# A sandwich transformer layer on eight cores: the last layernorm's rows go onto the residual by accumulating DMA

**Profile.** One profiled execution on the slowest core, in us unless ns is written; L12 is line 12 of the kernel. 1 busy time (PEld: TensorE's weight loads), 2 busy tenths in 40 slices (PEclk: granted clock), 3 DMA queues, 4 the chain that ended last, 5 costly groups with the idle time before them and its releaser, 6 DMA issues.

```text
span 1784.2 us, 30046 instructions; the slowest of 8 cores (1778.5 to 1784.2 us)
## 1 busy us (share of the span) xinstructions
PE 1668.7 (94%) x12133; PEld 1145.8 (64%) x12192; DVE 567.4 (32%) x1263; ACT 358.0 (20%) x579; POOL 128.8 (7%) x247
## 2 busy tenths in 40 slices
PE   3889899999997999999999999999999999999993
PEld 2556666666665444566666666666666788888883
DVE  4355555555556566311111111111111011111145
ACT  3334333333334222211111111111111000000013
POOL 1000000000001000000000000000001011111100
PEclk9999999999998999999999999999999999999997
DMA  9342323324215233633344434334446144444558
GB/s 243 69 83 46 72 51 66 55 48 79 53 37 107 95 142 142 146 62 61 69 72 72 71 65 67 62 68 71 72 71 115 22 71 72 69 74 69 117 150 259
DMA packets 43744, 153.24 MB, mean 86 GB/s; under 512 B 4880, under 2 KB 5920, under 8 KB 38992
## 3 DMA queue, kind: packets, MB, share of 16 engines
q0 software_dynamic: 34672, 102.99, 34.0%
q1 hardware_dynamic: 8928, 48.24, 7.6%
HBM read 235.09 MB, written 18.87 MB: 142 GB/s over the span
## 4 chain that ended last, share of the span: by engine, by line
PE 88%; DVE 5%; issue 2%; ACT 2%; DMA 2%; DVEq 0%; POOLq 0%; POOL 0%; ACTq 0%; SPq 0%
PE psum L553 87%; PE psum L557 1%; DVE a_V L851 1%; DMA a_xin<-x_l 1%; DVE psum L885 1%; ACT a_yb L1172 1%; DMA a_wb<-wq_d 1%; DVE a_yb L1021 1%; DVE a_yb L1015 1%; ACT a_h1b L1057 0%; DMA gwf<-gwt_d 0%; DVE a_Bb L861 0%; DVE a_gat L908 0%; DVE st L811 0%; DVE std L1004 0%
## 5 line engine op out<-in xcount | busy, mean ns | idle before, releaser
L553 PE MATMUL psum<-a_h2T,a_fw 128*128 128x384 bf16 x4128 | 671.3, 326 | 0.0
L553 PEld LDWEIGHTS psum<-a_h2T,a_fw 128*128 128x128 bf16 x4128 | 403.9, 98 | 266.8
L553 PE MATMUL psum<-a_wd,a_hdn 128*128 128x256 bf16 x3168 | 346.2, 273 | 0.7 <-DVE a_hdn L968 0.7
L553 PEld LDWEIGHTS psum<-a_wd,a_hdn 128*128 128x128 bf16 x3168 | 309.9, 98 | 36.9 <-issue 0.9
L553 PE MATMUL psum<-a_h1T,a_wb 128*128 128x384 bf16 x1536 | 289.8, 327 | 15.0 <-DMA a_wb<-wq_d 6.5
L968 DVE SCALAR_TENSOR_TENSOR a_hdn<-psum,cf,a_sg 128x384 bf16<-128x384 f32 x132 | 81.4, 617 | 595.7 <-PE psum L553 591.4
L553 PEld LDWEIGHTS psum<-a_h1T,a_wb 128*128 128x128 bf16 x1536 | 146.1, 98 | 101.8 <-issue 18.0
L1158 ACT ACTIVATE a_sg<-psum,cf 128x384 bf16<-128x384 f32 x132 | 76.4, 580 | 593.3 <-PE psum L553 593.3
L553 PE MATMUL psum<-a_wb,a_h1T 128*128 128x256 bf16 x1152 | 153.7, 276 | 21.8 <-DVE a_V L851 20.4
L1118 ACT ACTIVATE a_P<-psum 128x512 bf16<-128x512 f32 x192 | 108.7, 570 | 285.5 <-DVE psum L885 265.8
L885 DVE TENSOR_TENSOR psum<-psum,a_Bb 128x384 f32<-128x384 f32 (+3 forms) x240 | 115.5, 482 | 100.0 <-PE psum L553 74.6
(11 more groups left out here) (85 smaller groups left out, 820.1 us busy)
## 6 DMA issues: line engine op xcount, KB each, us to landing
a_wd<-wd_d POOLq DMA_DIRECT2D x88, 256.0 KB, 3.9
a_fw<-wg_d POOLq DMA_DIRECT2D x43, 512.0 KB, 5.3
a_fw<-wu_d POOLq DMA_DIRECT2D x43, 512.0 KB, 6.0
a_xin<-x_l SPq DMA_DIRECT2D x9, 1024.0 KB, 12.4
a_xb<-x_l SPq DMA_DIRECT2D x9, 1024.0 KB, 4.9
y_d<-a_xb SPq DMA_DIRECT2D x9, 1024.0 KB, 3.9
a_yb<-y_d SPq DMA_DIRECT2D x9, 1024.0 KB, 9.0
y_d<-a_yb SPq DMA_DIRECT2D x18, 512.0 KB, 5.1
```

The lines of the kernel that those rows point to most:

```text
L553: return e.matmul(out, lhsT, rhs, start=start, stop=stop, skip_group_check=True)
```

**Old kernel.**

| | value |
|---|---|
| time, median of three | 1784.08 us |
| the profiled execution's own time | 1785.76 us |
| its span, slowest core (core 6, role A) | 1784.2 us |
| span of core 3 (role B) | 1782.2 us |
| spans of all cores | 1778.5 to 1784.2 us |
| busy share PE / DVE / ACT / POOL | 94% / 32% / 20% / 7% |
| granted TensorE clock, mean by core | 0.984 to 0.990 |

**Reference program.**

```python
x = L0_attn_x                                    # (4, 2048, 2048) f32
x = x + _layernorm(attn(_layernorm(x)))          # 16 heads of 128, causal,
                                                 # gated by sigmoid(q @ gate_w.T + gate_b)
x = x + _layernorm(ffn(_layernorm(x)))
# ffn: g = (x @ gate_w.T) * gate_s ; u = (x @ up_w.T) * up_s     (2048 -> 5632)
#      out = ((silu(g) * u) @ down_w.T) * down_s                 (5632 -> 2048)
```

**Patch.** The residual goes straight to the output tensor `y` instead of `y2`, and is not fetched again. `ffo` is widened from seven to eight column blocks. The layernorm is applied to it in place, columns 0 to 1279 by VectorE and 1280 to 2047 by ScalarE, and GpSimd's queue adds the two pieces onto `y` with an accumulating DMA, after the store of that tile's residual has landed. The buffers `yb` and `f7` go. The ring of down weights keeps its 22 buffers in role B; in role A it moves, and has 15 buffers instead of 12.

```diff
-    WD, NWD = 165888, 12
+    WD = ([175104 + 2048 * i for i in range(7)] +
+          [STG + 2048 * i for i in range(8)])
...
-        self.ffo = sb("ffo", [128, r.NQ, 7, 256], F32, r.FFO)
+        self.ffo = sb("ffo", [128, r.NQ, DC, 256], F32, r.FFO)
...
 (VectorE, for each tile t)
-            f, mv, yb = self.f7[t % 2], k["mv"][t % 2], self.yb[t]
+            f, mv = self.ffo[:, t, DC - 1, :], k["mv"][t % 2]
...
-            V.wait_ge(s.y_biased, 2 * t + 1)
-            e.scalar_tensor_tensor(
-                yb[:, 0:1024].rearrange("p (a b) -> p a b", b=256),
-                self.ffo[:, t, 0:4, :], mv[:, 2:3],
-                yb[:, 0:1024].rearrange("p (a b) -> p a b", b=256),
-                ALU.mult, ALU.add).then_inc(s.y_made, 1)
-            V.wait_ge(s.y_biased, 2 * t + 2)
-            e.scalar_tensor_tensor(
-                yb[:, 1024:1792].rearrange("p (a b) -> p a b", b=256),
-                self.ffo[:, t, 4:7, :], mv[:, 2:3],
-                yb[:, 1024:1792].rearrange("p (a b) -> p a b", b=256),
-                ALU.mult, ALU.add)
-            e.scalar_tensor_tensor(
-                yb[:, 1792:2048], f[:, :], mv[:, 2:3], yb[:, 1792:2048],
-                ALU.mult, ALU.add).then_inc(s.y_made, 1)
+            V.wait_ge(s.y_shift, t + 1)
+            e.tensor_scalar(self.ffo[:, t, 0:5, :], self.ffo[:, t, 0:5, :],
+                            mv[:, 2:3], mv[:, 4:5], ALU.mult, ALU.add
+                            ).then_inc(s.y_top, 1)
...
 (ScalarE, for each tile t)
-            S.wait_ge(s.y_in[t], 16)
-            for half in range(2):
-                cols = slice(1024 * half, 1024 * half + 1024)
-                e.activation(yb[:, cols], yb[:, cols], ACT.Identity,
-                             bias=mv[:, 4:5]).then_inc(s.y_biased, 1)
+            e.activation(self.ffo[:, t, 5:8, :], self.ffo[:, t, 5:8, :],
+                         ACT.Identity, scale=mv[:, 2:3], bias=mv[:, 4:5]
+                         ).then_inc(s.y_bottom, 1)
...
 (SyncE)
-            e.dma_start(d["y2"][t], self.xb[t % 2][:, :]
+            e.dma_start(d["y"][t], self.xb[t % 2][:, :]
                         ).then_inc(s.spilled[t % 2], 16)
...
-        load_y(0)
-        load_y(1)
-        for t in range(r.NQ):
-            if t + 2 < r.NQ:
-                b, n = fill["d7", t]
-                Y.wait_ge(s.full[b], n)
-                load_y(t + 2)
-            for half in range(2):
-                cols = slice(1024 * half, 1024 * half + 1024)
-                Y.wait_ge(s.y_made, 2 * t + half + 1)
-                e.dma_start(d["y"][t][:, cols], self.yb[t][:, cols]
-                            ).then_inc(s.y_out, 16)
...
 (GpSimd, behind the last load of down weights)
+        for t in range(r.NQ):
+            G.wait_ge(s.spilled[t % 2], 16 * (t // 2 + 1))
+            G.wait_ge(s.y_top, t + 1)
+            e.dma_start(d["y"][t][:, 0:1280],
+                        self.ffo[:, t, 0:5, :].rearrange("p a b -> p (a b)"),
+                        accum_op=ALU.add).then_inc(s.y_out, 16)
+            G.wait_ge(s.y_bottom, t + 1)
+            e.dma_start(d["y"][t][:, 1280:2048],
+                        self.ffo[:, t, 5:8, :].rearrange("p a b -> p (a b)"),
+                        accum_op=ALU.add).then_inc(s.y_out, 16)
```

More of the change, by code:

```diff
@@ L82 @@
     FFO = 78848
-    WD, NWD = 136192, 22
+    WD = [136192 + 2048 * i for i in range(22)]
     P_AT, AVN_AT, ABSQ_AT = 181248, 187392, 105472
@@ L124, in __init__ @@
         self.y_shift = one("y_shift")
-        self.y_biased = one("y_biased")
-        self.y_made = one("y_made")
+        self.y_top = one("y_top")
+        self.y_bottom = one("y_bottom")
         self.wd_read = one("wd_read")
@@ L139, in __init__ @@
         self.ds_in = some("ds_in", 2)
-        self.y_in = some("y_in", 9)
         self.y_out = one("y_out")
@@ L486, in memory @@
                       r.GAT + 24576 + 2 * gw * i) for i in range(4)]
-        self.ffo = sb("ffo", [128, r.NQ, 7, 256], F32, r.FFO)
[L488 to L495, removed]
+        self.ffo = sb("ffo", [128, r.NQ, DC, 256], F32, r.FFO)
+        self.wd = [sb(f"wd{i}", [128, 4, 256], BF16, a)
+                   for i, a in enumerate(r.WD)]
+        self.NWD = len(r.WD)
     def bank(self, b, n=512):
@@ L738, in tensor @@
                 m = dc * WDS + j
-                T.wait_ge(s.wd_in[m % r.NWD], 16 * (m // r.NWD + 1))
+                T.wait_ge(s.wd_in[m % self.NWD], 16 * (m // self.NWD + 1))
                 if j == 0:
@@ L757, in tensor @@
                                  self.hdn[:, t, i, :],
-                                 self.wd[m % r.NWD][:, i % 4, :],
+                                 self.wd[m % self.NWD][:, i % 4, :],
                                  i == 0 and t % 2 == 0, i == ITN - 1)
@@ L768, in tensor @@
                 m = (DC - 1) * WDS + i // 4
-                T.wait_ge(s.wd_in[m % r.NWD], 16 * (m // r.NWD + 1))
+                T.wait_ge(s.wd_in[m % self.NWD], 16 * (m // self.NWD + 1))
                 ins = mm(self.bank(b, 256), self.hdn[:, t, i, :],
-                         self.wd[m % r.NWD][:, i % 4, :], i == 0,
+                         self.wd[m % self.NWD][:, i % 4, :], i == 0,
                          i == ITN - 1)
@@ L996, in vector @@
             b, n = fill["d7", t]
-            f, mv, yb = self.f7[t % 2], k["mv"][t % 2], self.yb[t]
+            f, mv = self.ffo[:, t, DC - 1, :], k["mv"][t % 2]
             V.wait_ge(s.full[b], n)
             V.wait_ge(s.ds_in[(DC - 1) % 2], 16 * DC // 2)
-            e.tensor_tensor(f[:, :], self.bank(b, 256), ds,
+            e.tensor_tensor(f, self.bank(b, 256), ds,
                             ALU.mult).then_inc(s.empty[b], 1)
@@ L1003, in vector @@
             after(parts)
-            after(step(e.bn_stats(std[:, t, DC - 1, :], f[:, :])))
+            after(step(e.bn_stats(std[:, t, DC - 1, :], f)))
             e.bn_aggr(mv[:, 0:2], std[:, t, :, :].rearrange("p a b -> p (a b)")
@@ L1163, in scalar @@
         for t in range(r.NQ):
-            mv, yb = k["mv"][t % 2], self.yb[t]
+            mv = k["mv"][t % 2]
             S.wait_ge(s.y_var, t + 1)
@@ L1211, in sync @@
                         ).then_inc(s.ds_in[dc % 2], 16)
-        def load_y(t):
-            Y.wait_ge(s.spilled[t % 2], 16 * (t // 2 + 1))
-            e.dma_start(self.yb[t][:, :], d["y2"][t]).then_inc(s.y_in[t], 16)
-        load_y(0)
-        load_y(1)
-        for t in range(r.NQ):
-            if t + 2 < r.NQ:
-                b, n = fill["d7", t]
-                Y.wait_ge(s.full[b], n)
-                load_y(t + 2)
-            for half in range(2):
-                cols = slice(1024 * half, 1024 * half + 1024)
-                Y.wait_ge(s.y_made, 2 * t + half + 1)
-                e.dma_start(d["y"][t][:, cols], self.yb[t][:, cols]
-                            ).then_inc(s.y_out, 16)
+        Y.wait_ge(s.spilled[0], 16 * ((r.NQ + 1) // 2))
+        Y.wait_ge(s.spilled[1], 16 * (r.NQ // 2))
         Y.wait_ge(s.y_out, 32 * r.NQ)
@@ L1294, in gpsimd @@
         for m in range(DC * WDS):
-            if m < r.NWD:
+            if m < self.NWD:
                 G.wait_ge(s.full[4 * ((r.NQ - 1) % 2) + 1],
@@ L1300, in gpsimd @@
             else:
-                dc, j = divmod(m - r.NWD, WDS)
+                dc, j = divmod(m - self.NWD, WDS)
                 if j < WDS - 1:
@@ L1306, in gpsimd @@
                     G.wait_ge(s.full[b], n)
-            e.dma_start(self.wd[m % r.NWD][:, :, :],
+            e.dma_start(self.wd[m % self.NWD][:, :, :],
                         d["wd"][m // WDS, m % WDS]
-                        ).then_inc(s.wd_in[m % r.NWD], 16)
+                        ).then_inc(s.wd_in[m % self.NWD], 16)
+        for t in range(r.NQ):
[8 more added lines that the diff above has]
+                        accum_op=ALU.add).then_inc(s.y_out, 16)
 def constants(nc):
@@ L1370, in build_program @@
                             kind="ExternalOutput").ap(),
-        "y2": nc.dram_tensor("y2_d", [9, 128, D], F32, kind="Internal").ap(),
     }
```

**Effect.** Slower: a run takes 0.72% more time than it did.

The changed kernel took 1797.58 us (median of four, 1796.32 to 1797.62) beside 1784.43 us for the kernel before (median of four): a ratio of 1.0072, 95% interval 1.0055 to 1.0090. It is slower by 13 us. The profiled execution took 1797.56 us; its slowest core is now core 5, of role B.

The account below looks back on a forecast made before the run. TensorE was taken to bound nearly the whole span, then accumulating transfers its end: on core 3 seven tiles at 6.0 us, 42 us from 1738 to 1780, and a landing give 1781 us, range 1769 to 1799.

Parts of the forecast that it names:

- A gain of 3 us: Whole kernel: of the 14.7 us that VectorE gives back, some 12 are lost again to the transfers.
- The last layernorm runs on behind TensorE and bounds the end: Core 3's end: 6.82 us a tile falls to about 4.3, under TensorE's 4.9; last rows ready near 1764.5, not 1779.2.
- the 1.6 that the prediction allowed: VectorE's new 1280-element pass in each tile: at most 1.6 us, estimated from the 1024-element pass that took 1.28.
- With free transfers core 3 ends at 1769 to 1773: End of core 3 if the transfers cost nothing: near 1769 to 1773 us, after rows ready near 1764.5.
- The transfers take over as the bound: End of the kernel: transfers may set it, seven tiles on core 3 taking 42 us, from 1738 to 1780.
- An addition costs its two reads: Accumulating transfers of the output: each costs what its two reads cost, 6.0 us for a tile of 1.05 MB.
- Behind the last landing there is nothing but the end: Close of core 3: transfers until 1780 us and a landing, ending near 1781, with no further term.
- The rival that the prediction named: Accumulating transfers: three times a plain store, 9 us a tile, seven tiles ending near 1802 us; slower given chance 0.28.
- the likeliest case: Whole kernel: faster by over 0.2%, chance 0.42, with 1781 us predicted from 6.0 us a tile.
- the nine tiles of the other role: Transfers of the other role's cores: start 12 us earlier and end within about a microsecond of core 3's.
- The two source reads: Price of an accumulating transfer: what its two reads cost, giving 6.0 us for a tile of 1.05 MB.

**Why the prediction was wrong.**

The main cause of the slower kernel is the rate of the accumulating DMA with all eight cores at it. Stored plainly from the same queue, the same pieces went at 377 GB/s and the kernel took 1775.3 us, 0.5% less than before; added, they went at 136 GB/s on the slowest core and it took 1797.58. A gain of 3 us was forecast, and 13 us were lost.

Point by point:

- **The last layernorm runs on behind TensorE and bounds the end; taking the passes out lets it keep up.** Right. On core 3, of role B, VectorE and ScalarE finish the last tile at 1765.5 us, where VectorE ended at 1779.2 before. The new pass of 1280 elements took 0.95 us, less than the 1.6 that the prediction allowed: 1.35 elements a ns, against 0.80 for the 1024 elements in 1.28 us of the pass before, which read two tensors. It made no difference, as TensorE was already the slower of the two.
- **With free transfers core 3 ends at 1769 to 1773.** Nearly right, a little too late: with plain stores from SyncE's queue core 3 ended at 1766.7 and the slowest core at 1769.4. With plain stores from GpSimd's queue core 3 ended at 1774.5, which contains the drain.
- **The transfers take over as the bound.** Right in kind: on cores 3, 5 and 6 the DMA engines' share is 1.02 to 1.19 in every stretch from the first additions until 1777 us, and no engine works behind 1769.
- **An addition costs its two reads, at the rate of the whole span's loads and stores: 6.0 us a tile of 1.05 MB.** This is the step that failed. It priced a core by itself and left out that eight add at once. With the additions of either role left out, a core that still added moved 208 to 212 GB/s, 5.0 us a tile; with all eight adding, the cores moved 142 to 176 between 1740 and 1764 us. From the first issue to the last landing core 3 needed 5.6 us a tile with the other role's additions left out (39.2 us for seven), and with all adding 7.1 (49.6 us); the slowest core needed 7.8 (54.7 us). TensorE delivers a tile in 4.8, so a backlog builds that nothing hides.
- **Behind the last landing there is nothing but the end.** This term was missing. GpSimd's drain holds the closing barrier for 4.4 to 4.5 us after the last addition has landed. With plain stores on the same queue it was 5.6 to 8.3, with the stores on SyncE's queue 0.1 to 0.2.

The sum for core 3 shows both misses. Forecast: first addition at 1738, 42 us for seven tiles, 1 for a landing, 1781 us. Measured: first issue at 1738.6, 49.6 us to the last landing, 4.5 us of drain and barrier: 1792.7, and the span is 1792.8. The additions were under-priced by 6.6 us and the end by 4.5. The drain alone doesn't turn the result: on the slowest core the last addition had landed only at 1791.5, 7 us above the 1784.2 of before without any drain. The cores' slowing of each other does. Between the trace with all adding and those with one role's additions left out, the time from a core's first issue to its last landing differs by 10.4 us (core 3) to 15.3 us (core 5, the slowest). Taken off each core's span, this leaves at most 1782.4 us, drain included, under the 1784.2 of before. With the other role's additions left out, the cores that still added did end at 1775.7 to 1779.8, though some had reached their first addition up to 4.0 us earlier.

The rival that the prediction named was an addition at three times a plain store, or 9 us a tile. In time it was nearer than the likeliest case, but by luck in part: the slowest core needed 7.8 us a tile, core 3 needed 7.1, and with half of the cores adding it was 5.5 to 5.7, so no such price belongs to an addition by itself. Its sum counted seven tiles only; at 9 us the nine tiles of the other role, begun 12 us earlier, would have ended near 1808 and not 1802. The measured time lies inside the range given, but on the other side of the kernel before.

The two source reads are the part of the price that held. The Trainium skill, Collectives: The Full Stack, in the section on the bandwidth ceiling, says of the adding collective (ReduceScatter) that it is slower because each chunk needs two source reads on one ring, not for the addition, and gives a ratio of 1.93 to the copying one. With half the cores adding, the same pieces went at 377 / 208 = 1.8 times the rate when stored plainly, so the trace agrees roughly.

Why eight cores slow each other is not settled. The HBM Reference of the Trainium skill, in its specifications, says that two cores share the bandwidth of one HBM domain. The runs agree with a shared limit but do not show whose it is: they switch off all cores of a role together, so that of each even and odd core one adds, and can't tell a pair from the whole chip. The amount of traffic fits too. These are core 3 and core 6 of the kernel before (from and to us, length, busy time by engine, PEclk, DMA share, GB/s):

```profile
1740.00:1764.00 24.00, 20.21 (x186) 17.86 (x183) 14.82 (x33) 9.66 (x12) 0.00 (x0) 1.00 0.97 303
1740.00:1764.00 24.00, 15.52 (x143) 13.66 (x140) 14.88 (x33) 9.71 (x12) 0.00 (x0) 0.90 0.98 280
```

There, with a load and a store for each tile, all eight cores moved 273 to 309 GB/s at a share of 0.96 to 1.01, below the 348 that the hardware queue moved when busy over the whole span. Counted as one read and one write of HBM for each added byte, the 142 to 176 GB/s of additions are 284 to 352 GB/s, about the same traffic. An estimate from those rows, two times 1.05 MB at 273 to 309 GB/s, gives 6.8 to 7.7 us a tile, close to the 7.1 to 7.8 measured on cores 3 and 5: the price of two passes over HBM may have been right and its rate taken from the wrong stretch. No run separates this from something that only additions meet, and adding from single cores or from one pair was not tried.

**What to carry to other kernels.**

An accumulating DMA takes work off the compute engines and puts it on the DMA engines: price it by its rate with all cores at it (here 142 to 176 GB/s, where plain stores of the same pieces went at 377), and compare that with the rate at which the tiles come, before the compute time saved is counted. Take the rate from a stretch in which the cores are as busy with transfers as they will be, and not from the mean of the span. Where the last transfers of a kernel stand on GpSimd's queue, count its drain behind the last landing, 4.4 to 4.5 us here with additions and 5.6 to 8.3 with plain stores; plain stores at the end went faster from SyncE's hardware queue (slowest core 1769.4 us against 1774.5).

**What the runs showed of the hardware.**

- The rate of an accumulating DMA (f32, SBUF to HBM, rows of 3 and 5 KB) was 208 to 212 GB/s a core with four cores adding, and 142 to 176 in the same stretch (1740 to 1764 us) with eight, at a full share of the DMA engines in both (1.06 to 1.07, and 1.12 to 1.18). Plain stores of the same pieces, eight cores at once, went at 377 when busy (core 3).
- GpSimd's drain held the closing barrier 4.4 to 4.5 us beyond the moment when the semaphore of its last addition let another engine go on. With plain stores on its queue the drain took 9.2 to 9.4 us from its own start, and the barrier opened 5.6 to 8.3 us behind that moment.
- Issuing an accumulating piece took GpSimd 0.85 us in the rows for 640 KB and 1.18 in the median for 384 KB, a plain one 0.53 and 0.54.
- An in-place pass of 1280 elements with two scalars per partition took VectorE 0.95 us; the pass of 1024 elements that reads a second tensor took 1.28.
